# Two expert routings: one root for two normalisations, small weights for the scores, places and sends per group, and expert weights prepared a phase earlier

## The diff under test

- Second routing: the second normalisation's statistics are no longer taken. With v the variance of the first, the factor of both together is 1/sqrt(v (1 + 1e-5) + 1e-10) as the code has it, so GpSimd takes 8 roots a group in one instruction instead of 4 and 4, and ScalarE makes the twice normalised row straight from the input (`raise_rows`).
- The gain and bias of the experts (64 one-column products, one sum, 8 scalings of 128x512) are folded into the weights in the normalising loop of the second layer's `phase_mlstm`, at steps 10 to 13 (TensorE) and 14 to 17 (VectorE).
- First routing: the products of the hidden layer with `rw2` have 32 columns of weights each, padded from 8, over 512 tokens, into four bands of 32 partitions; ScalarE copies them and a product with a 0/1 matrix adds the four bands for each token.
- First routing: the batch is one group instead of two, with 8 buffers of rows of half the size; the list of constants is read with 4 of its 8 columns.

```diff
+            def expert_bias(e):
+                pe.wait_ge(s["ln_loaded"], 32)
+                pe.wait_ge(s["ahead_loaded"], 16 * len(ahead))
+                for f in range(FT):
+                    last = pe.matmul(bank_a[:, 0, e * FT + f:e * FT + f + 1], wt[:, e, f * P:(f + 1) * P], ln_b[:, e:e + 1],
+                                     start=True, stop=True)
+                last.then_inc(s["w_bias"], 1)
...
+                if experts and 10 <= k < 14:
+                    expert_bias(2 * k - 20)
+                    expert_bias(2 * k - 19)
...
+            def scale_expert(e):
+                if e == 0:
+                    dve.wait_ge(s["w_bias"], E)
+                    dve.tensor_tensor(wt[:, :, F:F + FT], wt[:, :, F:F + FT],
+                                      bank_a[:, 0, 0:E * FT].rearrange("p (e f) -> p e f", e=E), ALU.add)
+                dve.tensor_scalar(wt[:, e, 0:F], wt[:, e, 0:F], ln_g[:, e:e + 1], None, ALU.mult)
...
-    C = 2 * T
-    NB = G // 2
+    PER = 1 if routed else 2
+    C = PER * T
+    NB = G // PER
+    DEEP = 8 // PER
...
-        loads = [(earlier[:, :], w["earlier"]), (ones[:, :], w["ones_b"]), (lists[:, :, :, :], w["lists"]),
+        loads = [(earlier[:, :], w["earlier"]), (ones[:, :], w["ones_b"]), (lists[:, :, :, :], w["lists"][:, :, :, 0:C]),
...
+            if PER == 1:
+                return i - 2 if i >= 2 else None
             return (i - 3) // 2 if i % 2 and i >= 3 else None
...
+                if PER == 1 and i >= 2:
+                    send(i - 2, 0)
+                if PER == 2 and i >= 4:
                     send((i - 4) // 2, i % 2)
...
+            def score_parts(g):
+                pe.wait_ge(s["r_kept"], g * FT + FT)
+                if g:
+                    pe.wait_ge(s["parts_kept"], g)
+                for f in range(FT):
+                    pe.matmul(ps[f * DH:(f + 1) * DH, :], rw2[:, f, :], rh[:, f, :], start=True, stop=True)\
+                      .then_inc(s["parts_ready"], 1)
...
-                        for f in range(FT):
-                            last = pe.matmul(o, rh[:, f, tok], rw2[:, f, :], start=(f == 0), stop=(f == FT - 1))
+                        last = pe.matmul(o, score_t[:, tok], by_expert[:, :], start=True, stop=True)
...
+            def raise_rows(g):
+                act.wait_ge(s["shifted"], g + 1)
+                for t in range(T):
+                    last = act.activation(row_of(g)[:, t, 0:D], x_in[:, g % 3, t, :], ACT.Identity,
+                                          scale=rstd[:, g % 2, T + t:T + t + 1], bias=shift[:, g % 2, t:t + 1])
+                last.then_inc(s["raised"], 1)
...
+                if not routed:
+                    dve.tensor_scalar(spread[:, g % 2, T:], mean_var[:, g % 2, :, 1], 1.0 + 1e-5, 1e-10, ALU.mult, ALU.add)
...
+                dve.scalar_tensor_tensor(shift[:, g % 2], mean_var[:, g % 2, :, 0], -1.0, rstd[:, g % 2, T:], ALU.mult, ALU.mult)
                 ln_apply(dve, xf[:, g % 2], x_in[:, g % 3], mean_var[:, g % 2], rstd[:, g % 2])
                 dve.drain().then_inc(s["normed"], 1)
-                ln_stats(dve, xf[:, g % 2], stats2[:, g % 2], mean_var2[:, g % 2], const["eps5"], spread2[:, g % 2])
+                dve.sem_inc(s["shifted"], 1)
                 dve.tensor_tensor(row_of(g)[:, :, D:2 * D], x_in[:, g % 3], xf[:, g % 2], ALU.add)
...
-            def normalise_again(g):
-                dve.wait_ge(s["rstd2_done"], g + 1)
-                ln_apply(dve, row_of(g)[:, :, 0:D], xf[:, g % 2], mean_var2[:, g % 2], rstd2[:, g % 2])
-                dve.drain()
```

More of the change, by code:

```diff
@@ L540, in phase_mlstm @@
         first = scan_out is not None
+        if experts:
+            wt, layer = experts
+            ln_g, ln_b = ph.sb("ln_g", [D, E]), ph.sb("ln_b", [D, E])
         c_in = ph.sb("c_in", [P, NC, T, D]) if first else None
@@ L649, in _ @@
                         sp.dma_start(to, frm).then_inc(s["ahead_loaded"], 16)
+                    if experts:
+                        sp.dma_start(ln_g[:, :], layer["ln_g"]).then_inc(s["ln_loaded"], 16)
+                        sp.dma_start(ln_b[:, :], layer["ln_b"]).then_inc(s["ln_loaded"], 16)
                 if g >= 1 and scan_out is not None:
@@ L1026, in _ @@
                     normalise(k - 1)
+                if experts and 14 <= k < 18:
+                    scale_expert(2 * k - 28)
+                    scale_expert(2 * k - 27)
                 for q in range(NQ):
@@ L1071, in phase_route @@
             rb1 = ph.sb("rb1", [P, FT])
-            rw2 = ph.sb("rw2", [P, FT, E])
+            rw2 = ph.sb("rw2", [P, FT, DH])
+            by_expert = ph.sb("by_expert", [P, E])
+            score_t = ph.sb("score_t", [P, GT])
+            ps = ph.psum("ps", [P, GT])
             rb2 = ph.sb("rb2", [P, T, E])
@@ L1085, in phase_route @@
         x_in = ph.sb("x_in", [P, 3, T, D])
-        rows = ph.sb("rows", [P, 4, C, RW])
+        rows = ph.sb("rows", [P, DEEP, C, RW])
         xft = ph.sb("xft", [D, 2, GT])
         stats, mean_var = ph.sb("stats", [P, 2, T, 6]), ph.sb("mean_var", [P, 2, T, 2])
[L1089 to L1092, removed]
+        NR = T if routed else 2 * T
+        rstd, spread = ph.sb("rstd", [P, 2, NR]), ph.sb("spread", [P, 2, NR])
+        minus_half, shift = ph.sb("minus_half", [P, NR]), ph.sb("shift", [P, 2, T])
         score = ph.sb("score", [P, T, E])
@@ L1117, in phase_route @@
         x_loaded = [ph.sem(f"x_loaded{k}") for k in range(3)]
-        sent = [ph.sem(f"sent{k}") for k in range(4)]
-        s = ph.sems("w_loaded", "x_used", "stats_done", "rstd_done", "stats2_done", "rstd2_done", "normed", "turned", "kept",
-                    "r_ready", "r_kept", "scored", "score_read", "top_done", "exp_done", "hot_done", "ranked", "placed",
+        sent = [ph.sem(f"sent{k}") for k in range(DEEP)]
+        s = ph.sems("w_loaded", "x_used", "stats_done", "rstd_done", "half_set", "shifted", "raised", "normed", "turned", "kept",
+                    "r_ready", "r_kept", "parts_ready", "parts_kept", "scored", "score_read", "top_done", "exp_done", "hot_done", "ranked", "placed",
                     "counted", "w_bias", "rows_known", "padded", "pad_ready", "table_done")
@@ L1123, in phase_route @@
         block = ph.block()
-        loads = [(earlier[:, :], w["earlier"]), (ones[:, :], w["ones_b"]), (lists[:, :, :, :], w["lists"]),
+        loads = [(earlier[:, :], w["earlier"]), (ones[:, :], w["ones_b"]), (lists[:, :, :, :], w["lists"][:, :, :, 0:C]),
                  (ramp[:, :], w["ramp"][:, 0:NT + 8])]
         if routed:
-            loads += [(rw1[:, :], w["rw1"]), (rb1[:, :], w["rb1"]), (rw2[:, :, :], w["rw2"]), (rb2[:, :, :], w["rb2"])]
+            loads += [(rw1[:, :], w["rw1"]), (rb1[:, :], w["rb1"]), (rw2[:, :, :], w["rw2"]), (rb2[:, :, :], w["rb2"]),
+                      (by_expert[:, :], w["by_expert"])]
         else:
-            loads += [(cent[:, :], w["cent"]), (ln_g[:, :], w["ln_g"]), (ln_b[:, :], w["ln_b"]), (ids[:, :], w["ids"]),
+            loads += [(cent[:, :], w["cent"]), (ids[:, :], w["ids"]),
                       (pad[:, RW - 1:RW].bitcast(I32), w["no_row"])]
@@ L1132, in phase_route, with row_of @@
         steps = range(-3, G + 2)
+        def row_of(g):
+            return rows[:, (g // PER) % DEEP, (g % PER) * T:(g % PER) * T + T, :]
         def batch_of(i):
+            if PER == 1:
+                return i - 2 if i >= 2 else None
             return (i - 3) // 2 if i % 2 and i >= 3 else None
@@ L1157, in _ @@
             sp.wait_ge(s["rows_known"], 1)
-            for k in range(4):
-                sp.wait_ge(sent[k], 16 * C * K * len(range(k, NB, 4)))
+            for k in range(DEEP):
+                sp.wait_ge(sent[k], 16 * C * K * len(range(k, NB, DEEP)))
             _, ends = nc.values_load_multi_w_load_instructions(
@@ L1171, in send @@
                     pool.wait_ge(s["placed"], b + 1)
+                    if not routed:
+                        pool.wait_ge(s["raised"], 2 * b + 2)
                 for c in range(half * T, half * T + T):
@@ L1176, in send @@
                             out_offset=bass.IndirectOffsetOnAxis(ap=route["slot"][:, k, b * C + c:b * C + c + 1], axis=0),
-                            in_=rows[:, b % 4, c, :], in_offset=None).then_inc(sent[b % 4], 16)
+                            in_=rows[:, b % DEEP, c, :], in_offset=None).then_inc(sent[b % DEEP], 16)
+            pool.wait_ge(s["half_set"], 1)
             for i in steps:
@@ L1182, in _ @@
                     pool.wait_ge(s["stats_done"], g + 1)
-                    ln_rstd(pool, spread[:, g % 2], const["minus_half"], rstd[:, g % 2])\
+                    ln_rstd(pool, spread[:, g % 2], minus_half[:, :], rstd[:, g % 2])\
                         .then_inc(s["rstd_done"], 1)
[L1185 to L1190, removed]
+                if PER == 1 and i >= 2:
+                    send(i - 2, 0)
+                if PER == 2 and i >= 4:
                     send((i - 4) // 2, i % 2)
```

(68 more changed lines are left out.)

18 lines of the change are left out of this document (8 added, 10 removed).

## The program it belongs to

```python
# layer 0, on layernorm(x)
score = relu(xf @ rw1 + rb1) @ rw2 + rb2          # 128 -> 512 -> 8
_, topi = top_k(score, 2); gate = softmax(where(mask, score, -inf))
out = sum_e gate[:, e:e+1] * (relu(xf @ W1[e] + b1[e]) @ W2[e] + b2[e])
# layer 1, on x = layernorm(x)
aff = x @ centroids.T; es = argmax(aff); alpha = sigmoid(aff[es])
h = layernorm2(xs) * ln_g[e] + ln_b[e]            # eps 1e-5 in both
ye = xs + relu(h @ w1[e].T + b1[e]) @ w2[e].T + b2[e]
out = alpha * ye + (1 - alpha) * xs
```

## Baseline

| what | us |
|---|---|
| time, median of 3 | 4415.19 |
| the profiled execution, its own time | 4418.76 |
| its span in the trace | 4416.7 |
| first routing, from its first instruction to the first of the experts' phase | 1096.95 to 1331.01 |
| second routing, the same | 3996.79 to 4218.40 |
| in 4022 to 4175: VectorE, GpSimd, TensorE busy, of 153.00 | 122.65, 71.80, 44.50 |
| in 1150 to 1170: VectorE, GpSimd, TensorE busy, of 20.00 | 9.95, 15.34, 18.50 |

### Its profile

One profiled execution on the slowest core, in us unless ns is written; L12 is line 12 of the kernel. 1 busy time (PEld: TensorE's weight loads), 2 busy tenths in 40 slices (PEclk: granted clock), 3 DMA queues, 4 the chain that ended last, 5 costly groups with the idle time before them and its releaser, 6 DMA issues. The chain is left out here.

```text
span 4416.7 us, 72223 instructions
## 1 busy us (share of the span) xinstructions
PE 3661.1 (83%) x22760; PEld 2239.7 (51%) x22761; DVE 3385.3 (77%) x5182; ACT 2631.9 (60%) x4943; POOL 1429.2 (32%) x1094
## 2 busy tenths in 40 slices
PE   3798989577859968999999999999999997593279
PEld 1233333356539954555555555555555554383268
DVE  7899999766433426899999999999999997676723
ACT  3567666334316746777777777777777774350045
POOL 4477777645570022112112111210211200152633
PEclk9899999865769977888888888888888898655589
DMA  1000000324112220000000000000000000421222
GB/s 47 0 0 0 0 0 0 122 76 133 56 60 65 67 71 5 6 10 11 7 10 11 10 6 11 11 8 9 11 10 6 11 3 30 149 62 38 90 82 67
DMA packets 172662, 151.58 MB, mean 34 GB/s; under 512 B 21834, under 2 KB 147547, under 8 KB 171876
## 3 DMA queue, kind: packets, MB, share of 16 engines
q1 hardware_dynamic: 158532, 117.77, 8.9%
q0 software_dynamic: 13824, 29.98, 2.3%
HBM read 88.47 MB, written 59.72 MB: 34 GB/s over the span
## 5 line engine op out<-in xcount | busy, mean ns | idle before, releaser
L2236 DVE COPY_PREDICATED at_tab<-at_bit,at_tab 128x1040 f32<-128x1040 int16 (+5 forms) x384 | 836.5, 2178 | 37.2
L477 POOL TENSOR_TENSOR sc_drive<-sc_num,sc_wx 128x1024 f32<-128x1024 f32 x128 | 459.2, 3588 | 178.2 <-DVE sc_wx L496 113.8
L1905 PE MATMUL at_pa<-at_qz,at_kf 32*128 32x512 f32 x512 | 310.3, 963 | 9.4 <-ACT at_th L2057 3.4
L501 DVE TENSOR_TENSOR_SCAN sc_h<-sc_decay,sc_drive 128x1024 f32<-128x1024 f32 x128 | 292.0, 2281 | 5.4 <-POOL sc_drive L477 5.4
L1845 POOL TENSOR_TENSOR at_xb<-at_x_in,at_bo 128x512 f32<-128x512 f32 x16 | 52.5, 3284 | 746.0 <-DVEq L2220 745.9
L2119 ACT ACTIVATE at_pr<-at_at,at_mx 128x128 f32<-128x128 f32 x1024 | 271.8, 416 | 31.4 <-DVEq L2226 24.5
L2072 ACT ACTIVATE at_vint<-at_pa,at_cols 128x512 int32<-128x512 f32 x256 | 176.1, 688 | 181.4 <-PE at_pa L1914 181.3
L1831 POOL DMA_INDIRECT at_yt<-ys,at_from_row x136 | 259.1, 1905 | 60.4 <-issue 60.4
L1914 PEld LDWEIGHTS at_pa<-at_tri,at_th 128*128 128x128 f32 x2048 | 247.4, 194 | 47.2 <-issue 29.7
L1587 ACT ACTIVATE f_hid<-f_pf,f_ws 128x128 f32<-128x128 f32 x840 | 240.8, 369 | 46.2 <-PE f_pf L1540 45.7
L1943 PE MATMUL at_at<-at_over,all_ident 128*128 128x512 f32 x512 | 262.2, 594 | 5.9 <-DVEq L2254 5.9
(11 more groups left out here) (342 smaller groups left out, 8165.5 us busy)
## 6 DMA issues: line engine op xcount, KB each, us to landing
x<-m_x_in SPq DMA_DIRECT2D x48, 256.0 KB, 2.4
m_x_in<-x SPq DMA_DIRECT2D x48, 256.0 KB, 3.4
f_xr<-xs SPq DMA_DIRECT2D x76, 129.0 KB, 2.1
f_xr<-xs SPq DMA_DIRECT2D x140, 64.0 KB, 1.8
ys<-f_yo SPq DMA_DIRECT2D x136, 64.0 KB, 1.6
r_x_in<-x SPq DMA_DIRECT2D x32, 256.0 KB, 2.7
W_wt<-in_l0f_cat SPq DMA_DIRECT2D x1, 4624.0 KB, 16.9
W_wt<-in_l1f_cat SPq DMA_DIRECT2D x1, 4624.0 KB, 15.8
```

The lines of the kernel that those rows point to most:

```text
L477: pool.tensor_tensor(drive[:, s], num[:, s], wx[:, s], ALU.mult).then_inc(drive_done, 1)
L501: dve.tensor_tensor_scan(h[:, :], decay[:, n % 2], drive[:, n % 2], 0.0, ALU.mult, ALU.add)
L1905: pe.matmul(pa[:, n % 2].rearrange("p (h q) -> p h q", h=HG), kf[own, c[2], tok_of(c)], qz[own, c[2], :, tok_of(c)], start=True, stop=True ...
L2236: dve.copy_predicated(tab[:, c, :, 0:n], bit[:, k % 2, :, 0:n], tab[:, c, :, 1 << k:W])
```

## Measured

| kernel | median us | runs |
|---|---|---|
| before, on the same chip | 4416.31 | 4414.93 to 4422.89 |
| after | 4341.09 | 4340.35 to 4342.65 |

A forecast was written before the change was run, and what follows sets the result against it. VectorE was taken to pace the second routing's loop, GpSimd's unbroken sends the first routing. Gains of 58 us (second) and 15 us (first), less 8 us in the gated memory, made 65 us: 4350 us, range 4334 to 4370.

The forecast's parts named there:

- VectorE paces the second routing, 2.55 us a group: Second routing's loop: VectorE loses second statistics and application, gains two four-column instructions; 2.55 us a group, 41 us over 16.
- GpSimd stays below VectorE's pace: Second routing: GpSimd's sends and roots take 13.8 us for two groups against about 15.3 on VectorE, so no gain lost.
- The opening, 17.4 us: Start of second routing: one-column products (13.8 us) and scalings (3.3 us), with nothing else running, leave; 17.4 us saved.
- Given back in the gated memory, 8 us: Gated memory: folded work returns, 4 us of scalings and about 4 us of gate products queued behind one-column products.
- First routing: the start of the row of sends decides: First routing: GpSimd never pauses between first and last send, so only the start matters; first send expected near 1130.
- a step of 10.4 us for batches of one group: First routing: with batches of one group, places come a step earlier, 10.4 us.
- Two more roots in the row: First routing: two more roots fall inside GpSimd's row of sends, costing 2 us.
- The small pieces of the constants' load, 5 us: First routing: list of constants, now 3072 pieces of 16 bytes, is awaited by every engine; estimated cost 5 us.
- The 32-column products: First routing's scores: their 3.8 us shrink, since eight 32-column passes over 512 tokens together took 1.06 us elsewhere.
- The way to the other side: Second routing: ScalarE's new pass becomes a 5 us wait in each of 16 steps; 4440 us with small pieces; slower 0.02.

## Afterwards

### Why the prediction was right, and where its terms were off

The prediction was 4350 us (4334 to 4370), a gain of 65 us; measured were 4341.1 us, a gain of 75.2. It split the gain into 58 us in the second routing, 15 in the first, and 8 given back in the gated memory. The traces show 60.1, 17.2 and 4.2. The unchanged phases together moved by 4.0 us in the same direction, less than the 5.4 us by which they differ from trace to trace. The prediction gave a chance of 0.96 to "faster". The gain of 1.7 per cent is clear of the noise; a gain of 2 per cent it is not, and the predicted range, 1.0 to 1.8 per cent below the time before, did not reach that either.

**The main cause** is the work taken from VectorE in the second routing. With that part alone the kernel took 4380.1 us against 4419.8 (39.7 us less, ratio 0.9892 to 0.9925), and the second routing 181.3 us against 221.5. With the whole change VectorE was busy 96.9 us instead of 134.0 from the first statistics to the last places. The second largest is the serial opening of that routing: with the experts' weights folded there again the change lost 14.3 of its 75.2 us by the times and 17.2 by the two phases.

**VectorE paces the second routing, 2.55 us a group.** The sum was right, the pace only up to the last roots. Predicted were 41 us over 16 groups, worked out from the durations of what leaves less 0.25 us for what comes; 40.2 were measured with it alone. The new small instructions are busy 0.34 us a group. That VectorE's work counts is shown from the other side too: with the twice normalised row made by VectorE again, the routing went from 161.4 to 173.9 us, VectorE busy 16.5 us more. The second trip to GpSimd and back had cost little: in the kernel before, VectorE waited 1.2 us for roots in the whole routing, with two trips a group. But the gain is not 2.55 us in each group. The places of the first five batches of two groups came 20.1 to 21.7 us apart before and 15.1 to 16.3 after, on average 2.8 us less a group; those of the last two came 8.4 and 5.6 us apart before and 6.9 and 5.5 after. And from the last roots on GpSimd works for 43.4 us and waits 1.2 of them, so VectorE hardly paces there. That sixteen equal shares give the right total is partly luck.

**GpSimd stays below VectorE's pace.** Right, but with little left. It was put at 13.8 us for two groups against 15.3 on VectorE; places of two groups came 15.1 to 16.3 us apart, and GpSimd waited for others in 9.6 of the 104.3 us of its row of sends. By these rows a further cut on VectorE can shorten that row by 9.6 us at most; no run made one.

**The opening, 17.4 us.** Right: the experts' weights were folded there with nothing beside it, and the first statistics now start 18.4 us earlier in the phase (23.4 to 5.0), the work and two loads. Put back, it cost that routing 20.7 us.

**Given back in the gated memory, 8 us.** The side was right, the size twice too large: 4.2 us, and 3.5 us won back when the fold was taken out. Both terms were too large, 4 us for the queue of the gate products behind the one-column products and 4 for the scalings. The products made one step longer, by 1.7 us. They took 9.5 us there instead of the 13.8 us that the sum took over from the routing's opening, where the granted clock was 0.50: the first quarter of them took 3.6 us at that clock and the others 1.8 to 2.1 at 0.90 to 1.00. And they filled gaps, as TensorE was busy 8.8 of 16.9 us in those steps before and 16.9 of 16.9 after. The scalings, 3.5 us of VectorE as recorded there, lengthened the way from the second running sum to the third from 21.2 to 22.9 us, by 1.7; the last two of the eight fell where VectorE had waited 1.0 us before, and from the third running sum to the fourth it is 16.4 us in both. Some 0.5 us more came ahead of all this, in a wait for inputs.

**First routing: the start of the row of sends decides.** Right. GpSimd's row of sends was 170.4 to 173.6 us long in every kernel, broken once for 0.3 us in the kernel after, and the phase moved with the first send: 55.0 us into it before, 34.5 after, 47.0 with batches of two groups, 36.6 with batches of one and the scores made as before. The first send was expected 22 us earlier, not counting the slower load of constants; it came 20.5 us earlier with 1.5 us of that load in it, so 22. The 22 us were not added up from parts, and the one part that was priced, a step of 10.4 us for batches of one group, was too small: with the scores made as before, batches of one group and the new order of hidden layer and turn brought the send from 55.3 to 36.6 us. So here luck had a share. Two more roots in the row were put at 2 us; the row was 172.7 to 173.6 us long in the four kernels with batches of one group and 170.4 to 171.1 in the four with batches of two, so they cost 2 to 3 us.

**The small pieces of the constants' load, 5 us.** This term was wrong. VectorE's first statistics came 7.2 us into the phase instead of 5.6, some 1.5 us later. It is the list: with the list whole and the 0/1 matrix loaded as well they came at 5.6, and over all kernels at 6.9 to 7.7 with the list in small pieces and at 5.6 to 6.4 without. No row of such a load stood behind the estimate.

**Which half of the first routing's change paid.** The prediction named both. With the scores as before and batches of one group the routing took 218.0 us, with the small weights and batches of two 226.2, with both 216.8, with neither 235.0. So batches of one group bring 17.0 us, small weights 8.8, both 18.2: they shorten the same wait, and either leaves little to the other. Two things blur this. The first three kernels have the hidden layer ahead of the turn and the last has not, and no run has that order alone, so a share of each gain may be its. And with neither the routing also took 234.0 and 240.2 us in other traces. The 32-column products were as short as a like product in the gated memory: eight passes ended within 1.07 us, though one is recorded as 0.60 us long. The Trainium skill, "TensorEngine Tiling (Array Packing)", section Performance Considerations, has 4x column tiling where the weights have 32 columns; the trace agrees that the passes overlap, as eight times 0.60 us would be 4.8 us. The product with the 0/1 matrix, which the prediction gave no price, took 1.06 us more, so that the scores went from 3.8 to 2.1 us of TensorE.

**The way to the other side.** ScalarE's pass over the rows in the second routing was feared as a wait of up to 5 us a step. VectorE waited for it 2.7 us in the whole phase.

### What to carry to other kernels

Find for each stage the engine that the others wait for, and ask of every part of a change either how much work it takes from that engine or by how much it lets it start earlier; these two made nearly all of the gain here. Two parts that shorten the same wait don't add: price them alone and together. A serial fold at the head of a phase is worth its length less what a loop with gaps charges for it: here 20.7 us in the routing against 3.5 us in the gated memory. Take the price of a product from rows at the clock of the place where it will run: the same 64 took 13.8 us in one phase and 9.5 in the other.

### What the runs showed of the hardware

- The time of a send on GpSimd was the same for both row sizes: 128 sends of 64 KB and 64 of 129 KB both came 1.26 us apart where nothing held them, of which the trace calls 0.96 us busy (single ones up to 1.9), and landed 2.2 us or more after issue. The Trainium skill, "Perfetto Trace Analysis", section "DMA Instruction — SWDGE (GPSIMD)", says that such an instruction ends in the profile when the last descriptor is made and not when the data has moved; the trace agrees with its 0.96 us against 2.2 us to landing.
- Eight roots in one instruction on GpSimd took 1.64 us where four took 1.01: one instruction of eight is 0.4 us cheaper than two of four.
- TensorE's granted clock was 1.00 from 1125 to 1155 us in the first routing of the kernel after, where the scores' 32 short products a group had gone and its busy share was 8.2 to 8.8 of 10 us; in the kernel before and in the one with the old scores it was 0.83 to 0.90 with 9.2 to 9.7 of 10 us busy. With the same instructions and 9.2 to 9.3 of 10 us busy it was also 0.67 for 30 us in one trace, where two steps of 10.3 us took 13.4 and 11.9; that is 4.7 of the 6 us by which the first send came later. 1.00 is the level of 2.4 GHz and 0.50 that of 1.2; the values between are shares of both. What made the clock choose was not tested.
